# One-core graph layer with a mixture of experts: the opening reordered, the first expert's weight work moved in the last row tile, and the residual formed in two VectorE passes

**Trace summary.** One profiled execution on the slowest core, in us unless ns is written; L12 is line 12 of the kernel. 1 busy time (PEld: TensorE's weight loads), 2 busy tenths in 40 slices (PEclk: granted clock), 3 DMA queues, 4 the chain that ended last, 5 costly groups with the idle time before them and its releaser, 6 DMA issues.

```text
span 929.8 us, 22695 instructions
## 1 busy us (share of the span) xinstructions
PE 879.6 (95%) x6795; PEld 787.9 (85%) x6796; DVE 647.1 (70%) x1409; ACT 631.9 (68%) x1125; POOL 259.2 (28%) x221
## 2 busy tenths in 40 slices
PE   0699999999999999999999899999999999999994
PEld 0579989998989889989898788888888888888883
DVE  7878889889889898898899836564444444444442
ACT  6788787878787878787877576655566556655561
POOL 1001010422322404223224052653322233222322
PEclk9899999999999999999999999999999999999998
DMA  9584756586668665866654899355333333333452
GB/s 336 152 323 168 297 208 236 224 324 232 237 242 310 235 241 221 323 231 237 241 223 168 238 242 380 55 120 114 52 49 52 58 47 52 52 51 53 50 79 27
DMA packets 114206, 166.89 MB, mean 179 GB/s; under 512 B 62752, under 2 KB 102240, under 8 KB 106336
## 3 DMA queue, kind: packets, MB, share of 16 engines
q1 hardware_dynamic: 91568, 139.81, 44.4%
q0 software_dynamic: 13440, 18.36, 11.6%
q10 hardware_dynamic: 9136, 7.91, 2.5%
HBM read 112.13 MB, written 43.70 MB: 168 GB/s over the span
## 4 chain that ended last, share of the span: by engine, by line
PE 85%; SPq 3%; DVE 3%; DMA 3%; ACT 2%; issue 2%; POOL 0%; DVEq 0%; ACTq 0%; POOLq 0%
PE acc_ps L1466 25%; PE y_ps L548 16%; PE h_ps L529 16%; PE acc_ps L1471 13%; PE tr_ps L1451 12%; SPq L360 2%; PE lg_ps L1495 1%; DVE stats L1110 1%; ACT mask L915 1%; PE ep_ps L1486 1%; DMA x_in<-in_x_dram 1%; DMA x_t<-expert_rows 1%; DMA b_all<-in_L_ffn_b_dram 1%; DVE cur L1130 0%; ACT h_f L585 0%
## 5 line engine op out<-in xcount | busy, mean ns | idle before, releaser
L1466 PE MATMUL acc_ps<-cur,inc_hi 128*128 128x512 f32 x1024 | 369.8, 399 | 6.2 <-DVE inc_lo L1162 6.2
L1471 PE MATMUL acc_ps<-cur,inc_lo 128*128 128x256 f32 x1024 | 290.7, 289 | 2.8 <-DVE inc_lo L1162 2.8
L585 ACT ACTIVATE h_f<-h_ps,b_scaled,relu_scale 128x256 f32<-128x256 f32 x288 | 142.1, 559 | 141.5 <-PE h_ps L529 140.7
L1466 PEld LDWEIGHTS acc_ps<-cur,inc_hi 128*128 128x128 f32 x1024 | 193.5, 189 | 45.0 <-DVE inc_lo L1162 6.7
L1471 PEld LDWEIGHTS acc_ps<-cur,inc_lo 128*128 128x128 f32 x1024 | 194.4, 190 | 5.2 <-DVE inc_lo L1162 3.4
L529 PE MATMUL h_ps<-x_t,w_resident 128*128 128x256 f16 x1728 | 194.6, 273 | 0.7 <-DMA x_t<-expert_rows 0.7
L548 PE MATMUL y_ps<-w_resident,h_hl 128*128 x1728 | 194.4, 273 | 0.7 <-DVE xhl L641 0.7
L628 DVE TENSOR_TENSOR h_hl<-h_f,h_hl 128x1024 f16<-128x1024 f32 x72 | 88.2, 1225 | 152.6 <-ACT h_hl L594 152.5
L1162 DVE TENSOR_TENSOR inc_lo<-tr_ps,inc_hi 128x1024 fp32r<-128x1024 f32 x128 | 156.0, 1219 | 50.3 <-ACT inc_hi L927 50.2
L529 PEld LDWEIGHTS h_ps<-x_t,w_resident 128*128 x1728 | 168.9, 98 | 20.6 <-issue 1.1
L548 PEld LDWEIGHTS y_ps<-w_resident,h_hl 128*128 128x128 f16 x1728 | 168.8, 98 | 20.5 <-issue 1.1
(11 more groups left out here) (162 smaller groups left out, 585.0 us busy)
## 6 DMA issues: line engine op xcount, KB each, us to landing
adj_tiles<-in_adj_dram SPq DMA_DIRECT2D x32, 2048.0 KB, 8.0
w_in<-in_L_ffn_w_dram SPq DMA_DIRECT2D x16, 1024.0 KB, 8.1
split_weights<-w_parts SPq DMA_DIRECT2D x14, 1024.0 KB, 5.6
w_resident<-split_weights SPq DMA_DIRECT2D x7, 2048.0 KB, 10.9
tok<-in_x_dram SPq DMA_DIRECT2D x32, 128.0 KB, 7.8
out_dram<-tok ACTq DMA_DIRECT2D x32, 128.0 KB, 1.8
rows<-token_inputs SPq DMA_DIRECT2D x7, 514.0 KB, 8.1
token_inputs<-xhl ACTq DMA_DIRECT2D x28, 128.0 KB, 1.8
```

What stands on the lines that cost most here:

```text
L585: nc.scalar.activation(h_f[:, f, :], h_ps[:, f, :], ACT.Relu, bias=b1s[:, bass.ds(e, 1), f], scale=ch[:, bass.ds(e, 1)]).then_inc(relu_rea ...
L1466: return nc.tensor.matmul(acc, inc_hi[:, g % 2, j * P:(j + 1) * P], cur[:, jc, :, :].rearrange("p h d -> p (h d)"), start=(jc == 0), stop= ...
L1471: return nc.tensor.matmul(acc[:, 0:D], inc_lo[:, g % 2, j * P:(j + 1) * P], cur[:, jc, 0, :], start=False, stop=False)
```

**Starting point.**

- median of 3 runs: 931.76 us (931.37 to 933.42)
- profiled execution, its own time: 931.77 us
- its span: 929.8 us
- TensorE busy, share of the span: 879.6 us, 95%
- VectorE busy: 647.1 us, 70%
- ScalarE busy: 631.9 us, 68%
- GpSimd busy: 259.2 us, 28%
- TensorE's share of the chain that ended last: 85%
- mean of one mask with its count (L915, ScalarE): 1140 ns
- mean of one `split_hi` (L927, ScalarE): 1019 ns
- mean of one `split_lo` (L1162, VectorE): 1219 ns
- mean of one `incidence` (L1147, VectorE): 1373 ns
- `add_half` (L934, ScalarE), 32 of them: 475 ns each
- residual's addition (L826, GpSimd), 32 of them: 1101 ns each

**Reference program.**

```python
def gnn(cur, inc_m):                       # cur = layernorm(x), inc_m = adj
    head = (inc_m > 0).astype(f32)
    head = head / max(sqrt(sum(head * head, -1)), EPS)
    inc = inc_m + head
    return (inc @ cur) / sum(inc, -1)

def ffn(flat, router_w, router_b, w1, b1, w2, b2):
    gates = softmax(flat @ router_w + router_b)
    top_vals, top_idx = top_k(gates, 2);  top_vals /= sum(top_vals)
    hidden = relu(flat @ w1[e] + b1[e]);  eout = hidden @ w2[e] + b2[e]
    return sum of top_vals * eout over the two experts of a row

x = x + gnn(layernorm(x), adj)
x = x + ffn(layernorm(x), ...)
```

**Change tried.** Three things. (1) The opening (normalisation, first counts, first incidence groups and the splits of row tile 0) is written as one explicit list for ScalarE and one for VectorE. `ln_apply` is cut in two: the normalised rows, and, as `ln_high`, their high part. In chunks 4 to 7 ScalarE normalises three rows of four instead of two, and VectorE one. The counts of tile 0 come ahead of chunk 3's `ln_apply`, and the statistics of later chunks stand at other places; two of tile 2's counts move into tile 1. (2) In the last row tile the weight work of expert 0 moves later by one or more groups. (3) `part = acc_high * rdeg + x_res`, done by ScalarE (`add_half`) and GpSimd (`epilogue`) before, is one VectorE `scalar_tensor_tensor` that reads PSUM, at the head of `residual`; ScalarE and GpSimd no longer take part.

```diff
--- before.py
+++ after.py
@@ -210,7 +210,7 @@
 
         def by_act(c):
 
-            return 3 if c < 4 else 2
+            return 3
 
         def act_rows(c):
             return sum(by_act(b) for b in range(c))
@@ -231,7 +231,7 @@
         count_ready, inc_ready = sem("count_ready"), sem("inc_ready")
         cnt_ready, root_ready, rinv_ready = sem("cnt_ready"), sem("root_ready"), sem("rinv_ready")
         transposed, hi_ready, lo_ready, multiplied = sem("transposed"), sem("hi_ready"), sem("lo_ready"), sem("multiplied")
-        deg_ready, rdeg_ready, part_ready, part_x_ready = sem("deg_ready"), sem("rdeg_ready"), sem("part_ready"), sem("part_x_ready")
+        deg_ready, rdeg_ready, part_x_ready = sem("deg_ready"), sem("rdeg_ready"), sem("part_x_ready")
         x2_ready, x2_stats, x2_moments, sd_ready, rstd_ready = (
             sem("x2_ready"), sem("x2_stats"), sem("x2_moments"), sem("sd_ready"), sem("rstd_ready"))
         xn_ready, xhi_ready, xlo_ready, xnT_psum, xnT_ready = (
@@ -819,13 +819,6 @@
             numbers(pay_last[:, :, ID:ID + 1].rearrange("p t o -> p (t o)"), [[P, BT]], LATE * P, 1)
 
 
-            def epilogue(t, u):
-
-                pool.wait_ge(part_ready, t + 1)
-                wait(pool, res_loaded[u % 2], (t // 2 + 1) * 16 if is_static(t) else ((t - u % 2) * 8 + 16))
-                nc.gpsimd.tensor_tensor(part[:, u % 2, :], part[:, u % 2, :], x_res[:, u % 2, :], ALU.add
-                                        ).then_inc(part_x_ready, 1)
-
             def low(t, u):
 
                 pool.wait_ge(xhi_ready, t + 1)
@@ -855,7 +848,6 @@
                                                  pay_last[:, j, :], None).then_inc(row_scattered, 16)
 
             def step(t, u, i):
-                epilogue(t, u)
                 if not is_static(t) or t >= 1:
                     low(t - 1, u - 1)
                 last = is_static(i) and i == NT // 4 - 1
@@ -901,6 +893,8 @@
                 for k in range(by_act(c)):
                     nc.scalar.activation(cur_f[:, c % 2, k, :], x_chunk(c)[:, k, :], ACT.Identity,
                                          bias=nmr[:, c % 2, k:k + 1], scale=rstd[:, c % 2, k:k + 1]).then_inc(cur_f_ready, 1)
+
+            def ln_high(c):
                 act.wait_ge(cur_f_ready, act_rows(c + 1))
                 act.wait_ge(cur_f_ready_dve, XCH * (c + 1) - act_rows(c + 1))
                 nc.scalar.activation(cur[:, c * XCH:(c + 1) * XCH, 0, :], cur_f[:, c % 2, :, :], ACT.Copy
@@ -925,14 +919,6 @@
                 act.wait_ge(transposed, t * GROUPS + g + 1)
                 wait(act, multiplied, t * GROUPS + g - 1)
                 nc.scalar.activation(inc_hi[:, g % 2, :], tr_ps[:, g % 2, :], ACT.Copy).then_inc(hi_ready, 1)
-
-            def add_half(t, u):
-
-                b = u % 2
-                act.wait_ge(multiplied, (t + 1) * GROUPS)
-                act.wait_ge(rdeg_ready, t + 1)
-                nc.scalar.activation(part[:, b, :], acc_ps[:, b, D:2 * D], ACT.Copy, scale=rdeg[:, b:b + 1]
-                                     ).then_inc(part_ready, 1)
 
             def root_variance(t, u):
 
@@ -1007,9 +993,8 @@
                     if u == 3 and g == 0:
                         high_weights(i, 0, 1)
                         root_weights(i, 1)
-                    if u == 3 and g == 1:
+                    if u == 3 and g == 3:
                         high_weights(i, 1, 0)
-                    if u == 3 and g == 2:
                         high_weights(i, 1, 1)
                     return
                 if u % 2 == 0 and g >= 2 and (u == 2 or not is_static(i) or i >= 1):
@@ -1024,52 +1009,68 @@
                     square_weights(i, u // 2, g // 2)
 
 
-            ln_root(0)
-            ln_root(1)
-            ln_apply(0)
-            ln_root(2)
-            ln_apply(1)
-            ln_root(3)
-            ln_apply(2)
-            ln_apply(3)
-            ln_root(4)
-            count(0, 0, 0)
-            count(0, 0, 1)
-            ln_root(5)
-            count(0, 0, 2)
-            count(0, 0, 3)
-            sqrt_count(0, 0)
-            act.wait_ge(b1_summed, 1)
-            nc.scalar.activation(b_norm[:], lg_ps[:, 0:E], ACT.Sqrt).then_inc(b1_rooted, 1)
-            ln_apply(4)
+            def opening():
+
+                ln_root(0)
+                ln_root(1)
+                ln_apply(0)
+                ln_high(0)
+                ln_root(2)
+                ln_apply(1)
+                ln_root(3)
+                ln_high(1)
+                ln_apply(2)
+                act.wait_ge(b1_summed, 1)
+                nc.scalar.activation(b_norm[:], lg_ps[:, 0:E], ACT.Sqrt).then_inc(b1_rooted, 1)
+                count(0, 0, 0)
+                ln_high(2)
+                count(0, 0, 1)
+                count(0, 0, 2)
+                count(0, 0, 3)
+                ln_root(4)
+                ln_apply(3)
+                sqrt_count(0, 0)
+                ln_high(3)
+                ln_apply(4)
+                ln_root(5)
+                ln_high(4)
+                split_hi(0, 0, 0)
+                count(1, 1, 0)
+                ln_root(6)
+                ln_apply(5)
+                split_hi(0, 0, 1)
+                ln_high(5)
+                ln_apply(6)
+                ln_root(7)
+                ln_high(6)
+                count(1, 1, 1)
+                split_hi(0, 0, 2)
+                ln_apply(7)
+                ln_high(7)
+                split_hi(0, 0, 3)
+                count(1, 1, 2)
+                count(1, 1, 3)
+                sqrt_count(1, 1)
+                count(2, 2, 0)
 
             def step(t, u, i):
-                start = is_static(t) and t == 0
+                if is_static(t) and t == 0:
+                    opening()
+                    return
                 behind = lambda k: not is_static(t) or t >= k
                 ahead = lambda k: not is_static(t) or t + k < NT
                 for g in range(GROUPS):
                     split_hi(t, u, g)
-                    if start and g <= 1:
-                        ln_root(g + 6)
-                    if start and g <= 2:
-                        ln_apply(g + 5)
-                    if start and g >= 1:
-                        count(1, 1, g - 1)
-                    if start and g == 3:
-                        count(1, 1, 3)
-                        sqrt_count(1, 1)
-                    if g == 0 and behind(1):
-                        add_half(t - 1, u - 1)
-                        if ahead(1):
-                            count(t + 1, u + 1, GROUPS - 1)
-                    if g >= 1 and ahead(2) and not start:
+                    if is_static(t) and t == 1 and g == 0:
+                        count(2, 2, 1)
+                        count(2, 2, 2)
+                    if g == 0 and behind(1) and ahead(1):
+                        count(t + 1, u + 1, GROUPS - 1)
+                    if g >= 1 and ahead(2):
                         count(t + 2, u + 2, g - 1)
-                    if start and g == 3:
-                        for q in range(GROUPS - 1):
-                            count(2, 2, q)
                     if g == 1 and behind(2):
                         high(t - 2, u - 2)
-                    if g == 2 and ahead(1) and not start:
+                    if g == 2 and ahead(1):
                         sqrt_count(t + 1, u + 1)
                     if g == 2 and behind(1):
                         root_variance(t - 1, u - 1)
@@ -1081,7 +1082,6 @@
                     weights(u, i, g)
 
             tiles_looped(act, step, 1, 1)
-            add_half(NT - 1, 3)
             high(NT - 2, 2)
 
             def after(s):
@@ -1165,6 +1165,11 @@
             def residual(t, u):
 
                 b = u % 2
+                dve.wait_ge(multiplied, (t + 1) * GROUPS)
+                dve.wait_ge(rdeg_ready, t + 1)
+                dve.wait_ge(res_loaded[b], (t // 2 + 1) * 16 if is_static(t) else (t - b) * 8 + 16)
+                nc.vector.scalar_tensor_tensor(part[:, b, :], acc_ps[:, b, D:2 * D], rdeg[:, b:b + 1], x_res[:, b, :],
+                                               ALU.mult, ALU.add).then_inc(part_x_ready, 1)
                 dve.wait_ge(part_x_ready, t + 1)
                 if not is_static(t) or t >= 2:
                     wait(dve, x2_stored[b], (t - b) * 8)
@@ -1219,35 +1224,58 @@
                                                ).then_inc(logits_ready, 1)
 
 
-            ln_stats(0)
-            ln_stats(1)
-            ln_norm(0)
-            ln_stats(2)
-            ln_norm(1)
-            ln_low(0)
-            ln_stats(3)
-            ln_norm(2)
-            ln_low(1)
-            dve.wait_ge(b1_turned, 1)
-            nc.vector.tensor_copy(b1t[:], ep_ps[:, 0:E * FC].rearrange("p (e c) -> p e c", c=FC)).then_inc(b1_squared, 1)
-            dve.wait_ge(b1_squared, 1)
-            nc.vector.tensor_tensor(b1_sq[:], b1t[:], b1t[:], ALU.mult).then_inc(b1_squared, 1)
-            dve.wait_ge(b1_squared, 2)
```

(94 more changed lines are left out.)

**Estimate beforehand.** TensorE, with 95% of the span, was taken to bound the kernel. Opening 4.3 plus last tile 2.7 minus residual 0.6 gave 6.4 us gained, so 925.4 us, range 922.5 to 928.8.

**Effect.** The edit saved 0.65% of the run time.

The changed kernel takes 925.08 us in the median of 10 runs (922.41 to 928.11), the kernel before 931.31 us beside it. The ratio is 0.9935, 95% interval 0.9922 to 0.9948: 0.65% faster. The profiled execution of the changed kernel took 927.78 us, with a span of 925.9 us; it lies above the median, and the text comes back to why.

A forecast was written before the change was run, and what follows sets the result against it.

The forecast's parts named there:

- The opening: Row tiles 0 and 1: earlier counts and splits start tile 1's first product near 50.6 us; net gain 4.3 us.
- The last tile: Last row tile: with weight work behind, ScalarE's wait for `w_scale` and TensorE's resulting loss go; gain 2.7 us.
- The expert phase should only shift: Experts after the row tiles: expected merely to move earlier, with no term of its own in the sum.
- The residual: Each row tile: VectorE gets one more pass of about 0.47 us; 0.6 us lost over all tiles.
- the tight place: Third group of a u = 3 tile: `inc_lo` ends at 278.77, TensorE wants it near 278.85; overdrawn by some tenths.
- the sum of 6.4 us: Whole kernel: opening 4.3 plus last tile 2.7 minus residual 0.6 us, giving 925.4 us.
- The other side: 30 steady row tiles: VectorE falls behind 0.5 us each, 15 us, giving 940 us; chance of slower 0.04.

The follow-up runs named there:

- the change, second profile: The changed kernel run and profiled again with no edit, beside the kernel with `b2` early; 926.16 us, ratio to the kernel before 0.9943.

**Why the total was met, and where the steps were right and wrong.**

The main cause of the measured 0.65% (925.08 us after 931.31) is the new opening. With the new opening alone the kernel took 927.54 us against 931.57, 4.0 us less, ratio 0.9951 (0.9932 to 0.9971). By their new order VectorE and ScalarE reach the operands of the first products of tiles 0 and 1 earlier: TensorE waits 0.93 us instead of 4.48 before the first product, and tile 1's first product starts at 50.15 us instead of 55.46. Which of the moves inside the two lists earned how much was not separated.

**The opening: right.** The forecast put the first transposes at 26.4 us, the first product at 31.8 and tile 1's first product at 50.6; they came at 26.28, 31.49 and 50.15 (27.76, 35.57 and 55.46 before). It gave back 0.6 us for two counts moved into tile 1; the trace shows a new wait of 0.35 us there, and a lead that shrinks from 5.3 to 4.5 us. The net was forecast as 4.3 us. It is 4.0 us in the times, and 3.4 to 4.1 us in the traces: the kernel with the new opening alone reaches the router's first rank product in the row tiles at 154.93 us, three executions of kernels that differ from it up to there in nothing but the opening at 158.33, 158.74 and 159.06. That spread comes with TensorE's clock: in the old opening the matmuls behind a wait of over 4 us ran at half speed, and the third group's transposes came at 40.12, 40.48 and 40.85 us in these three. The forecast had no term for it.

**The last tile: right on the wait, wrong on its worth.** ScalarE's wait of 4.94 us for the weight scale held up the third high part, and TensorE lost 2.77 us to it. In the changed kernel ScalarE waits 0.39 us there, behind the last high part, and TensorE not at all. The forecast booked 2.7 us for that. With this part of the change alone the kernel took 931.58 us against 930.84, ratio 1.0008 (0.9995 to 1.0021): TensorE came to the experts 3.5 us earlier, but the bias `b2`, without which it cannot go on in the second expert tile, was issued only 1.1 us earlier; it stood 2.84 us for it and then ran 48 matmuls in 7.08 us instead of 5.41.

**"The expert phase should only shift": wrong, and this is the step that failed.** The forecast followed TensorE, VectorE and ScalarE up to the last row product and took the rest as moved along. It did not ask what else the experts' start waits for. SyncE issues, in one order, gathers for expert tiles 0 to 3, the load of expert 3's weights, gathers for tiles 4 to 7, and then the load of the second bias `b2`, which VectorE needs for its first combine of an expert's product. In the profiled executions that load was issued 5.7 us earlier than before (547.87 after 553.61), while TensorE arrived 7.8 us earlier (528.61 after 536.38). TensorE's wait before the second product of expert tile 1 grew from 0.68 to 3.11 us, and the clock granted behind that wait was 0.55 in the mean from 555 to 560 us, so that 48 matmuls took 8.06 us in place of 5.41. In another execution the wait was 2.66 us, the clock stayed at 1.00, and the matmuls took 5.41 us. With only the load of `b2` issued ahead of the gathers, the changed kernel took 921.78 us against 926.16 on the same chip, the wait was gone and the clock stayed at 1.00. With the same edit the kernel before took 930.26 us against 930.84, ratio 0.9990 (0.9976 to 1.0004). So about 4 us of the change's gain were lost to the place of one transfer, and this place cost 2.2 us at most before.

Why `b2` lost 2.1 us of the 7.8 us lead is only seen, not shown by a run of its own. The two transposes of the first gather after the load of expert 3's weights took 5.01 us when they were issued 1.1 us behind it (the change), 4.37 us at 1.6 us behind (last tile alone), and 2.62 us at 3.6 us behind (the kernel before). With the load of `b2` between them as well they took 8.11 us. That gather waits for the last row product and the load does not, so removing the last tile's wait brings the two together. That they slow each other fits all of these, and the 2.4 us would be the whole of what `b2` lost, but no run kept everything else equal.

**The residual: wrong in sign, small.** The forecast added 0.47 us per tile to VectorE, took the ScalarE and GpSimd passes that fall away as off the path, found the third group of each fourth tile without slack, and booked 0.6 us of loss. With the residual moved alone the kernel took 929.97 us against 931.57, ratio 0.9986 (0.9970 to 1.0001), and four row tiles took 61.85 us instead of 61.96. In the tight place the step from one group's transposes to the next took 3.78 us in the kernel before (277.97 to 281.75) and 3.66 us with the residual moved alone (277.15 to 280.81): so TensorE had already lost 0.1 us there, and did so no longer. Two terms were missed. The first is ScalarE's pass. It had to wait for the end of the tile before, and a mask and the copy of the high part in the second group stood behind it: that copy started 1.7 us after its transposes (272.10 after 270.39), and 1.1 us without the pass (270.65 after 269.58), so VectorE comes to the tight place half a microsecond earlier. The second is what the added pass displaces. Before, `incidence` in the second group started at 274.68 us beside a GpSimd subtraction (274.62, 0.67 us long) and took 1.69 us; the usual is 1.28. In the changed kernel the new pass, which reads PSUM, stands beside that subtraction (269.20 to 269.67 and 269.41 to 270.08) and takes 0.47 us, and `incidence` comes after it with 1.28 us. Over the kernel `incidence` fell from a mean of 1373 to 1278 ns, 12.1 us in all, against 15.5 us for the added pass. From 60 to 530 us of the kernel before, all 28 `incidence` passes that ran beside such a subtraction took 1.69 or 1.70 us, and all others but one at most 1.29; with the residual moved alone none took more than 1.29.

The Trainium skill, "SBUF — State Buffer", section "SBUF: two separate sides", says that a VectorE operation with two SBUF inputs and a GpSimd operation that reads SBUF lock each other out of a shared port pair, and that the later one waits for the whole of the earlier. The trace agrees on who is slowed: `incidence` has two SBUF inputs and starts 0.06 us after the subtraction, and is longer; the residual pass has one input in PSUM and is not. On the size it agrees in part: the rest of the subtraction's 0.67 us would be 0.61 us, and `incidence` is 0.41 us longer.

The total was met by luck, because errors met. The row tiles gained 1.8 us more than the sum of 6.4 us (7.8 us, and 0.4 us of new wait at 528.61 before the first expert product, make 8.2); most of that is the residual, which gave about 0.8 us (0.1 us in each four tiles) where 0.6 us of loss was booked. The handover, booked as nothing, took 5.1 us back in the one profiled execution (a lead of 7.8 us at the first expert product, of 2.7 us at 561.91) and 2.0 us in the other (8.0 and 6.0 us). The spread of the changed kernel (922.4 to 928.1 us) has room for handovers milder than either of the two that were profiled; which of them occur is open.

**The other side.** The danger that the forecast named was VectorE falling behind by 0.5 us in each steady tile, 15 us in all. It did not happen: the changed kernel's timeline shows no wait of TensorE in the row tiles after 54.45 us.

**What to carry to other kernels.**

When a stage ends earlier, list everything that the next stage waits for, also the queue of an engine that computes nothing, and ask of each how much earlier it comes; the gain is that of the slowest. A load that is needed first should not be issued behind others that are needed later: here its place was worth 4.4 us after the change, and 2.2 us at most before it. A wait of TensorE costs its length and, in some executions, a stretch at half the clock behind it, so its removal, or its appearance, can be worth more than its row shows. A pass on an engine that is off the critical path is not free to keep either: what stands behind it in that engine's order, and what it meets on another engine, can be on the path.

**What the runs showed of the hardware.**

- Waits of nearly the same length were followed by different clocks, and their length does not sort them. After TensorE had stood 2.66 us (the change, second profile), 2.77 us (the kernel before) and 2.82 us (residual alone), the next matmuls ran at full speed. After 2.78 us (opening alone), 2.84 us (last tile alone) and 3.11 us (the change, first profile) they ran slower. After 2.78 us in the kernel before with `b2` early they ran at full speed for 1.3 us and then slower (0.66 in the mean from 530 to 535 us). What decides is not shown. The wait of 2.82 us with a matmul of the full-speed length behind it, and the stages around the 2.84 us wait:

```profile
528.64 0.39 PE L1458 MATMUL acc_ps<-cur,inc_lo 128*128 128x256 f32 x1 [2.82 <-DVE inc_lo L1144]
```

```profile
555.00:560.00 5.00, 2.16 (x15) 1.60 (x15) 2.29 (x8) 3.92 (x7) 0.95 (x1) 0.87 1.01 419
560.00:565.00 5.00, 5.00 (x38) 4.09 (x37) 4.09 (x11) 0.00 (x0) 3.27 (x2) 0.79 1.01 389
```

- Work moved to the busier engine can leave its total unchanged: with the residual moved alone VectorE took over a pass of 0.48 us per tile, 15.5 us in all, and was busy 646.6 us after 647.1, since passes of its own that had run beside GpSimd's became shorter, `incidence` alone by 12.1 us.
